# Attention over pairs of heads instead of single heads, in a graph kernel on one core

## The edit

The walk goes over 24 groups g instead of 16 heads; a group is one tile of 128 rows of both heads of a pair. The six score matmuls of a group alternate between the heads, whose operands lie on rows 0 to 63 and 64 to 127. In step g TensorE makes the scores of group g+2, turns two tiles (unit g-4) and weighs V with two tiles (unit g-5). The odd head of a pair is weighed first, into all 128 partitions of bank 7, then the even one into partitions 0 to 63, so that one ScalarE and one VectorE instruction take out both. The logits are negated with a running minimum, which serves as bias of the exponential as it is; the separate VectorE instruction for the bias goes. The order of work in a step of VectorE and of ScalarE is another: copies of turned tiles come first, then the result, then logits or exponentials.

```diff
+PAIRED = H // 2 * NT
+SLOTS = 8
+TURN = 4
+WEIGH = 5
+TAKE = WEIGH + NT
...
+        def turned_tile(n):
+            p, j = divmod(n, 2 * NT)
+            return p, 1 - j // NT, j % NT
+        def prob_tile(g, e):
+            return prob[2 * (g // NT % 2) + e][:, g % NT * N:(g % NT + 1) * N]
...
@@ GpSimd
+            for g_ in range(PAIRED):
+                pool.wait_ge(rsum, g_ + 1)
+                for e in range(2):
+                    g.tensor_scalar(prob_tile(g_, e), prob_tile(g_, e), inverse_at(2 * g_ + e), 1.0, ALU.mult,
+                                    ALU.mult).then_inc(prob_ready, 1)
...
@@ ScalarE
+            def softmax(g):
+                if g % NT == 0 and g >= 2 * NT:
+                    act.wait_ge(p_turned, 2 * (g - NT))
+                for e in range(2):
+                    n = 2 * g + e
+                    act.wait_ge(logit_made, n + 1)
+                    a.activation(prob_tile(g, e), logit_slot(n), ACT.Exp, scale=-1.0, bias=low_at(n),
+                                 accum_out=sum_at(n)).then_inc(exp_done, 1)
+            def take_pt(u):
+                for n in (2 * u, 2 * u + 1):
+                    act.wait_ge(p_turned, n + 1)
+                    if n >= 2 * NT:
+                        act.wait_ge(pv_done, n - 2 * NT + 1)
+                    a.activation(pt_slot(pt_hi, n), bank[4 + n % 3][:, 0:N], ACT.Copy).then_inc(pt_hi_made, 1)
+            def take_o(p):
+                act.wait_ge(pv_done, 2 * NT * (p + 1))
+                a.activation(o_hi[:, p * N:(p + 1) * N], bank[7][:, 0:N], ACT.Identity,
+                             bias=bias_col[:, 5 * KT + p:5 * KT + p + 1]).then_inc(o_hi_made, 1)
...
-            for i in range(2, H + 4):
-                if i <= H:
-                    softmax(i - 1)
...
-                if 3 <= i < H + 3:
-                    take_pt(i - 3)
-                if i >= 4:
-                    take_o(i - 4)
+            for g in range(1, PAIRED + TAKE):
+                if 0 <= g - TURN < PAIRED:
+                    take_pt(g - TURN)
+                if g >= TAKE and (g - TAKE) % NT == 0:
+                    take_o((g - TAKE) // NT)
+                if g < PAIRED:
+                    softmax(g)
...
@@ VectorE
+            def logits(g):
+                v.wait_ge(score_done, g + 1)
+                for e in range(2):
+                    n = 2 * g + e
+                    if n >= SLOTS:
+                        v.wait_ge(exp_done, n - SLOTS + 1)
+                    t = g % NT
+                    d.tensor_tensor_reduce(logit_slot(n), bank[n % 4][:, 0:N], mask[:, t * N:(t + 1) * N],
+                                           -SCORE_SCALE, -ABSENT * 10, ALU.add, ALU.min,
+                                           low_at(n)).then_inc(logit_made, 1)
+            def take_pt_lo(u):
+                for n in (2 * u, 2 * u + 1):
+                    v.wait_ge(pt_hi_made, n + 1)
+                    d.tensor_tensor(pt_slot(pt_lo, n), bank[4 + n % 3][:, 0:N], pt_slot(pt_hi, n),
                                     ALU.subtract).then_inc(pt_ready, 1)
...
-            for i in range(1, H + 4):
-                if 2 <= i < H:
-                    logits(i)
-                if i <= H:
-                    sums(i - 1)
-                if 3 <= i < H + 3:
-                    take_pt_lo(i - 3)
-                if i >= 4:
-                    take_o_lo(i - 4)
...
+            for g in range(PAIRED + TAKE):
+                if 0 <= g - TURN < PAIRED:
+                    take_pt_lo(g - TURN)
+                if g >= TAKE and (g - TAKE) % NT == 0:
+                    take_o_lo((g - TAKE) // NT)
+                if 2 <= g + 1 < PAIRED:
+                    logits(g + 1)
+                if g < PAIRED:
+                    sums(g)
...
@@ TensorE
+            def scores(g):
+                p, t = divmod(g, NT)
+                if g >= 2:
+                    pe.wait_ge(logit_made, 2 * g - 2)
+                else:
+                    pe.wait_ge(v_ready, 2 * g + 2)
...
+                for n, (l, r) in enumerate(((t2_hi, t2_hi), (t2_hi, t2_lo), (t2_lo, t2_hi))):
+                    for e in range(2):
+                        q = slice(DH * e, DH * (e + 1))
+                        last = mm(bank[(2 * g + e) % 4][:, 0:N], l[q, sq], r[q, sk], start=n == 0, stop=n == 2)
+                last.then_inc(score_done, 1)
+            def turn_p(u):
...
+                for n in (2 * u, 2 * u + 1):
+                    p, e, m = turned_tile(n)
+                    if n >= 3:
+                        pe.wait_ge(pt_ready, n - 2)
                     for t in range(NT):
+                        if n % (2 * NT) == 0:
+                            pe.wait_ge(prob_ready, 2 * (p * NT + t + 1))
...
                     last.then_inc(p_turned, 1)
+            def weigh_v(u):
+                for n in (2 * u, 2 * u + 1):
+                    p, e, m = turned_tile(n)
+                    if n % (2 * NT) == 0 and p >= 1:
+                        pe.wait_ge(o_ready, p)
+                    pe.wait_ge(pt_ready, n + 1)
+                    sv = slice(m * D + p * P, m * D + p * P + (e + 1) * DH)
+                    three(bank[7][0:(e + 1) * DH, 0:N], v2_hi[:, sv], v2_lo[:, sv], pt_slot(pt_hi, n), pt_slot(pt_lo, n),
+                          m == 0, m == NT - 1).then_inc(pv_done, 1)
...
+            first_wo = PAIRED - 1
+            for g in range(PAIRED + WEIGH):
+                k = g - first_wo
+                if g + 2 < PAIRED:
+                    scores(g + 2)
+                if 0 <= k < 4:
+                    pe.wait_ge(logit_made, 2 * PAIRED)
+                    pe.wait_ge(o_ready, k + 1)
+                    pe.wait_ge(lo_split, U_WO + k + 1)
                     n_tile(k * UNIT, o_hi, o_lo, k * N, 0, k == 0, False)
+                if 0 <= g - TURN < PAIRED:
+                    turn_p(g - TURN)
+                if 0 <= k < 4:
                     n_tile(k * UNIT, o_hi, o_lo, k * N, 1, k == 0, False)
+                if g >= WEIGH:
+                    weigh_v(g - WEIGH)
```

More of the change, by code:

```diff
@@ L119, in build @@
         erow_s = sb("erow_s", 3 * P, I32, erow_at + 8 * P * 4, EC)
-        logit = sb("logit", 2 * NT * N, F32, z1)
+        logit_a = sb("logit_a", 2 * NT * N, F32, z1)
+        logit_b = sb("logit_b", 2 * N, F32, z1b + 2 * NT * N * 4)
         prob = [sb(f"prob{i}", NT * N, F32, at) for i, at in
-                enumerate((z1 + 6 * NT * N * 4, z1 + 7 * NT * N * 4, z1b))]
+                enumerate((z1b, onehots, z1 + 6 * NT * N * 4, z1 + 7 * NT * N * 4))]
         pt_hi = sb("pt_hi", 2 * NT * N, F32R, z1 + 2 * NT * N * 4)
@@ L207, in build @@
         tw3 = sb("tw3", 4, F32)
-        sm = sb("sm", 3 * 4 * NT, F32)
+        sm = sb("sm", 3 * SLOTS, F32)
         stats = sb("stats", NT * 12, F32)
@@ L259, in build @@
         logit_made = sem("logit_made")
-        negmax = sem("negmax")
         exp_done = sem("exp_done")
@@ L330, in x1t_tile, with logit_slot, low_at, sum_at @@
                 .rearrange("p (k n) -> p k n", k=KT // 2)[:, :, t * P:(t + 1) * P]
+        def logit_slot(n):
+            n %= SLOTS
+            return logit_a[:, n * N:(n + 1) * N] if n < 2 * NT else logit_b[:, (n - 2 * NT) * N:(n - 2 * NT + 1) * N]
+        def low_at(n):
+            return sm[:, n % SLOTS:n % SLOTS + 1]
+        def sum_at(n, wide=1):
+            return sm[:, SLOTS + n % SLOTS:SLOTS + n % SLOTS + wide]
+        def inverse_at(n, wide=1):
+            return sm[:, 2 * SLOTS + n % SLOTS:2 * SLOTS + n % SLOTS + wide]
+        def pt_slot(pt, n):
+            return pt[:, n % (2 * NT) * N:(n % (2 * NT) + 1) * N]
+        def turned_tile(n):
[3 more added lines that the diff above has]
+            return prob[2 * (g // NT % 2) + e][:, g % NT * N:(g % NT + 1) * N]
         block = ctx.enter_context(nc.Block())
@@ L364, in _ @@
                     load(i * RING + j, j)
-            sp.wait_ge(score_done, H * NT)
+            sp.wait_ge(score_done, PAIRED)
             sp.dma_start(x1[:, :], x_nat).then_inc(xres_loaded, 16)
@@ L417, in _ @@
                 split_lo(U_WO + j, j)
[L419 to L426, removed]
+            for g_ in range(PAIRED):
[3 more added lines that the diff above has]
+                                    ALU.mult).then_inc(prob_ready, 1)
+                if g_ == 4:
                     split_lo(U_WO + RING - 1, RING - 1)
@@ L550, in _ @@
                 take_v(n)
-            for i in range(2, H + 4):
-                if i <= H:
-                    softmax(i - 1)
-                if i == 2:
+            for g in range(1, PAIRED + TAKE):
[5 more added lines that the diff above has]
+                    softmax(g)
+                if g == 2:
                     split_unit(U_WO + RING - 1)
-                if 3 <= i < H + 3:
-                    take_pt(i - 3)
-                if i >= 4:
-                    take_o(i - 4)
             for r in range(R):
@@ L824, in take_v_lo @@
                                 ALU.subtract).then_inc(v_ready, 1)
```

(62 more changed lines are left out.)

## The program it belongs to

```python
q = x @ wq.T + bq;  k = x @ wk.T + bk;  v = x @ wv.T + bv
q2 = (q @ wiq.T + biq).reshape(N, H, D).transpose(1, 0, 2)      # N 384, H 16, D 64
k2 = (k @ wik.T + bik).reshape(N, H, D).transpose(1, 0, 2)
v2 = (v @ wiv.T + biv).reshape(N, H, D).transpose(1, 0, 2)
mask = _build_mask(edge_index, edge_type, edge_type_weights, x.dtype)
scores = jnp.einsum('hnd,hmd->hnm', q2, k2) * scale + mask[None]
attn = jax.nn.softmax(scores, axis=-1)
out = jnp.einsum('hnm,hmd->hnd', attn, v2)
return out.transpose(1, 0, 2).reshape(N, OUT_F) @ wo.T + bo
# then: layer norm, a relational convolution over 8 edge types with a gate, layer norm
```

## Baseline

| | |
|---|---|
| time, median of 3 runs | 851.35 us (849.9 to 853.07) |
| span of the profiled execution | 851.2 us |
| PE busy | 816.0 us (96%) |
| PEld / DVE / ACT / POOL busy | 696.2 / 448.2 / 304.1 / 391.1 us |
| chain that ended last: PE / DVE / issue / ACT | 83% / 10% / 2% / 2% |
| mean granted TensorE clock | 0.980 |

### One profiled run, no edit

How to read it: one execution, slowest core, us unless ns; L and a number is a source line. 1 busy time by engine, 2 the same in 40 slices (tenths; PEclk the granted TensorE clock), 3 DMA queues, 4 the chain that set the end, 5 groups by cost and what they waited for, 6 DMA issues and landing times.

```text
span 851.2 us, 11636 instructions
## 1 busy us (share of the span) xinstructions
PE 816.0 (96%) x4052; PEld 696.2 (82%) x4052; DVE 448.2 (53%) x820; ACT 304.1 (36%) x476; POOL 391.1 (46%) x212
## 2 busy tenths in 40 slices
PE   8987999899999999996999999999999999999996
PEld 7975988778888788885878888888888888887875
DVE  5279788675789788577682222222222222223776
ACT  5422222222223687655622233332222223323422
POOL 3733343433438534254564444444444444445761
PEclk9989999999999799997999999999999999999999
DMA  9922233313222000522243333333223233333321
GB/s 344 391 80 80 68 99 99 100 51 99 94 79 99 1 2 1 198 76 100 77 148 99 101 107 104 107 99 99 99 99 99 99 103 106 110 101 124 103 71 74
DMA packets 24283, 89.12 MB, mean 105 GB/s; under 512 B 2947, under 2 KB 2947, under 8 KB 24118
## 3 DMA queue, kind: packets, MB, share of 16 engines
q1 hardware_dynamic: 24246, 88.62, 30.3%
HBM read 87.03 MB, written 1.57 MB: 104 GB/s over the span
## 4 chain that ended last, share of the span: by engine, by line
PE 83%; DVE 10%; issue 2%; ACT 2%; DMA 1%; POOL 1%; DVEq 0%; SPq 0%; ACTq 0%; POOLq 0%
PE bank L1052 23%; PE bank L1054 22%; PE bank L1053 22%; PE bank L1337 4%; PE bank L1094 4%; PE bank L1334 4%; PE bank L1157 2%; DVE src_oh L742 2%; DVE dup_junk L733 2%; DVE dst_oh L744 2%; DVE one_digit L884 1%; DMA raw<-weights 1%; PE bank L1276 1%; DVE key_row L723 1%; POOL w_lo L408 1%
## 5 line engine op out<-in xcount | busy, mean ns | idle before, releaser
L408 POOL TENSOR_TENSOR w_lo<-raw,w_hi 128x1024 fp32r<-128x1024 f32 x141 | 356.6, 2534 | 393.2 <-ACT w_hi L490 316.8
L490 ACT ACTIVATE w_hi<-raw 128x1024 fp32r<-128x1024 f32 x104 | 109.8, 1056 | 196.4 <-PE bank L1054 196.4
L1054 PE MATMUL bank<-w_hi,mean_lo 128*128 128x512 f32 x384 | 150.6, 392 | 0.0
L1052 PE MATMUL bank<-w_hi,mean_hi 128*128 128x512 f32 x384 | 149.6, 390 | 1.0 <-DVE mean_lo L1006 1.0
L1053 PE MATMUL bank<-w_lo,mean_hi 128*128 128x512 f32 x384 | 150.5, 392 | 0.0
L1003 DVE TENSOR_TENSOR bank<-bank,rcount 128x384 f32<-128x384 f32 x64 | 36.3, 567 | 213.9 <-PE bank L1337 213.6
L1052 PEld LDWEIGHTS bank<-w_hi,mean_hi 128*128 128x128 f32 x384 | 72.2, 188 | 15.3 <-DVE mean_lo L1006 1.2
L1054 PEld LDWEIGHTS bank<-w_hi,mean_lo 128*128 128x128 f32 x384 | 72.0, 188 | 15.2
L1053 PEld LDWEIGHTS bank<-w_lo,mean_hi 128*128 128x128 f32 x384 | 72.0, 188 | 13.8
L1094 PE MATMUL bank<-dst_oh,src_oh 128*128 128x384 bf16 x306 | 59.3, 334 | 14.1 <-DVE dst_oh L744 13.8
L1052 PE MATMUL bank<-xt_hi,w_hi 128*128 128x384 f32 x192 | 68.0, 354 | 1.6 <-issue 1.4
(11 more groups left out here) (167 smaller groups left out, 1527.8 us busy)
## 6 DMA issues: line engine op xcount, KB each, us to landing
raw<-weights SPq DMA_DIRECT2D x144, 512.0 KB, 3.3
key_src<-keys_src SPq DMA_DIRECT2D x4, 816.0 KB, 9.1
key_dst<-keys_dst SPq DMA_DIRECT2D x4, 816.0 KB, 9.3
xt_raw<-x_t SPq DMA_DIRECT2D x4, 384.0 KB, 5.3
x<-x_nat SPq DMA_DIRECT2D x1, 1536.0 KB, 6.4
out_dram<-result SPq DMA_DIRECT2D x6, 256.0 KB, 2.0
row_bias<-bo SPq DMA_DIRECT2D x1, 512.0 KB, 7.2
row_bias<-bias SPq DMA_DIRECT2D x1, 512.0 KB, 4.4
```

Source lines behind the costliest of these rows:

```text
L408: g.tensor_tensor(w_lo[:, s], raw[:, s], w_hi[:, s], ALU.subtract).then_inc(lo_split, 1)
L490: a.activation(w_hi[:, s], raw[:, s], ACT.Copy).then_inc(hi_split, 1)
L1052: mm(dst, l_hi, r_hi, start=start, stop=False)
L1054: return mm(dst, l_lo, r_hi, start=False, stop=stop)
```

## Timing with the edit

New time over old: 1.032, so slower.

| | before | after |
|---|---|---|
| time, median | 850.62 us (4 runs) | 878.26 us (877.5 to 878.5, 4 runs) |
| ratio, 95% interval | | 1.032 (1.030 to 1.034) |
| span of the profiled execution | 851.2 us | 876.5 us |
| attention walk, first score matmul to the first product of the third tile of the output projection | 89.2 us (278.88 to 368.05) | 115.9 us (277.56 to 393.46) |
| time from one score run to the next, at the full clock | 4.48 us a head, 2.99 us per two tiles | 3.86 us a group of two tiles |

A forecast was written before the change was run, and what follows sets the result against it. TensorE set the pace before; afterwards a loop through VectorE's copies and logits was to bind. 851 us + 15 for the loop + 2 for filling and last logits + 2 for low clock = 870 us, range 856 to 887 (8 in 10).

The forecast's parts named there:

- a loop closed by VectorE's order: Attention walk: VectorE copies turned tiles before making logits, so next scores wait on those copies; 14 to 22 us more.
- The length of the loop: Attention walk, scores through turns, copies and logits to next scores: 3.8 to 4.3 us, against 3.0 before.
- two hi copies and the last lo copy: Copies of turned tiles between transposes and logits: 0.8 us for both hi copies, 0.5 for the last lo copy.
- The two logits: VectorE's logits for a group, between its copies and the next scores: 1.1 us.
- TensorE's own work in a step: TensorE's work in one step of the attention walk, without waits: about 2.8 to 3.3 us.
- The excess of the ordinary step: Attention walk: a step takes 3.8 to 4.3 us against 3.0, over about 17 steps; 15 us in the sum.
- the single take-out: Result of a pair of heads: one evacuation a pair, counted among the work removed from all engines.
- the low clock: Attention walk: repeated TensorE stalls could bring more time at a reduced granted clock, some 5 us or more; 2 counted.
- The filling of the longer pipeline and the last logits: Attention walk: filling the longer pipeline and the last logits add 2 to 3 us; 2 in the sum.
- The way to the other side: Attention walk: early copies keep the loop from binding, paired scores overlap, seven pairs save 1.2 us each: 843 us; faster by over 0.5%, 0.11.

## Looking back

### Why the prediction was right

The change was forecast at 870 us, in a range of 856 to 887; the kernel took 878.3 us against 850.6. The main cause was forecast; one term of the sum was missing and two were too small.

The main cause, a loop closed by VectorE's order: forecast and shown. In each step VectorE now copies the lo parts of the turned tiles out before it makes the next logits. TensorE's scores wait for logits of the step before, turns stand behind the scores, copies behind the turns, logits behind the copies. Moving the logits ahead of the copies, and nothing else, took the kernel from 878.3 to 858.9 us, which is 19.4 of the 27.6 us lost. In the old kernel, moving the copies and the head's result ahead of the logits, and nothing else, took it from 851.0 to 886.7 us; there the loop runs through the weighing and the result as well. So the order is the cause, with the paired layout or without it. ScalarE's order is not: with its exponentials put back ahead of its copies the kernel took 888.7 us.

The length of the loop: forecast at 3.8 us with overlapping scores and 4.3 without; the chain shows 3.85, and the scores overlap. Its pieces agree less well than their sum. The forecast had two hi copies and the last lo copy in the loop, 1.3 us; the chain runs through one hi copy and both lo copies, 1.55 us with the handovers (300.90 to 302.45). The two logits were put at 1.1 us and take 0.94. That two matmuls on different halves of the rows run at once is also what the Trainium skill says, in "TensorE: Matmul & The Clock Gate", section "Part 3: Packing small matmuls — row/col tiling"; the trace agrees, with six score matmuls in 0.72 us up to the first transpose where nine of one head took 1.77. TensorE's own work in a step was put at 2.8 us with overlap and is 2.6 (3.85 less its stall of 1.22).

The excess of the ordinary step was forecast at 0.8 us and is 0.87. Between 285.8 and 364.1 us of the span there are 17 steps, as forecast; 0.87 us each are 14.8 us, where the sum had 15 for this term.

One term was missing: the wait for a pair's result. Bank 7 holds one result, and the weighing of the next pair starts only when both parts of it have been taken out; with the copies of turned tiles ahead of that take-out, TensorE idles 1.83 us once a pair. The forecast priced the single take-out as work saved and did not ask where it stood in the order. In the five such steps among the 17 it costs 0.82 us more than an ordinary step (4.68 against 3.86), 4.1 us together. With the logits moved ahead alone the kernel still lost 10.4 us in seven such waits; with the take-out moved ahead on ScalarE and VectorE as well it fell from 858.9 to 844.9 us.

Two terms were too small. For the low clock two us were counted, with "some 5 us or more" named as possible. The 17 steps took 78.4 us; 50.8 at the old pace of 2.99, 14.8 for the loop and 4.1 for the result leave 8.7 us, and these lie in steps that the granted clock made longer (5.65 against 4.68 us with the result, 4.92 against 3.85 without). But the kernel before lost time to the low clock too: from 288.14 to 298.30 us it took 10.16 us for nine transposes and one head, which take 5.46 at the full clock. So by estimate the change added 8.7 less 4.7, or 4.0 us. The mean granted clock over 290 to 362 us was 0.83, against 0.94 before and 1.00 in the kernel with both orders changed: here most of the low clock came with the stalls and went with them.

The filling of the longer pipeline and the last logits were put at 2 us. What is left of the walk's 26.7 us for all that lies outside the 17 steps is 3.8 us by this estimate; no run takes it apart. Terms together: 15 + 2 + 2 was said, and 14.8 + 4.1 + 4.0 + 3.8 = 26.7 us was found in the walk.

The way to the other side was 843 us if the loop did not bind, seven pairs saving 1.2 us each. With the loop removed and the result's wait cut from 1.83 to 0.36 us the same layout took 844.9 us. That the total came so near is in part luck: a pair saves 0.57 us (8.39 against 8.96), half of what was said, and more than half of the 6.1 us gained lies outside the ordinary pairs, the shorter stretch of low clock at the walk's start among it.

### What to carry to other kernels

When a change reorders an engine's program inside a software pipeline, follow one round trip through all engines and count it in steps: if work for the next step stands behind work that needs this step's output, and the round trip is longer than what the pacing engine has to do, the round trip becomes the step, however idle the engines are. Put what feeds the pacing engine first, and take the last reader of a single buffer ahead of bulk copies. Here fewer instructions lost 3% in the wrong order and gained 0.8% in the right one.

### What the runs showed of the hardware

Matmuls that use different halves of the rows overlap without being neighbours in the program. With three matmuls of one head, then three of the other, six took 0.74 us up to the next transpose, as against 0.72 in turns. The time stayed at 878.3 us in the changed kernel, and at 844.8 in the one with the logits and the result moved ahead. The trace of the kernel before already shows one such overlap, where the last tile of an even head meets the first of the odd one:

```profile
283.88 0.34 PE L1052 MATMUL bank<-t_hi 64*128 64x384 f32 x1
...
284.25 0.50 PE L1052 MATMUL bank<-t_hi 64*128 64x384 f32 x2
284.53 0.39 PE L1053 MATMUL bank<-t_lo,t_hi 64*128 64x384 f32 x2
```

The granted clock dropped after short stalls, though not after each. In the kernel after, TensorE was idle 1.21 us before the scores at 303.45 and 1.83 us before the weighing at 306.88, and from there to about 312.6 us the granted clock was 0.50, the lower of its two levels (1.54 us for six transposes at 310.36 against 0.87 at 323.29). After nearly the same stalls, 1.22 us before 317.89 and 1.83 before 321.32, it stayed at 1.00. With the logits alone moved ahead, and 1.9 us of idle once a pair, it was 0.83 over 300 to 320 us and 1.00 over 320 to 350. With waits of at most 0.4 us once a pair it stayed at 1.00 from 298 us on. What decides between the two levels is not shown.
